# Four-row-tile mixing, larger loads, 512-column down products and new engine orders in a mixed FFN block

**Profiler page.** The page is one execution under the profiler, slowest core; times in us unless marked ns, Lnnn a source line. Parts: engine busy times, 40 slices in busy tenths (PEclk is TensorE's granted clock), DMA queues, the critical chain, the costliest instruction groups (busy, mean ns, idle before and its releaser), DMA issues.

```text
span 86.7 us, 1047 instructions
## 1 busy us (share of the span) xinstructions
PE 80.7 (93%) x399; PEld 66.5 (77%) x399; DVE 66.0 (76%) x84; ACT 35.2 (41%) x49; POOL 2.6 (3%) x7
## 2 busy tenths in 40 slices
PE   3992899999999999999999999999999999999980
PEld 1330898898888876888888889888889999998850
DVE  0039947599339969999999999989999999950150
ACT  0194449990696173439744235045574000000000
POOL 7400000000000000000000000000000000000000
PEclk9999759999999999999999999999999999999999
DMA  0989995000000000000000000000000000033033
GB/s 16 350 237 386 387 395 225 0 0 8 0 0 0 0 0 0 0 0 0 0 0 0 11 0 0 0 4 0 0 0 0 0 8 0 0 123 119 0 121 121
DMA packets 3685, 5.44 MB, mean 63 GB/s; under 512 B 320, under 2 KB 2368, under 8 KB 3680
## 3 DMA queue, kind: packets, MB, share of 16 engines
q1 hardware_dynamic: 2816, 4.20, 13.8%
q10 hardware_dynamic: 816, 1.05, 3.4%
q0 software_dynamic: 48, 0.13, 0.6%
HBM read 4.33 MB, written 1.05 MB: 62 GB/s over the span
## 4 chain that ended last, share of the span: by engine, by line
PE 62%; DVE 17%; ACT 11%; DMA 4%; POOL 2%; issue 1%; POOLq 0%; DVEq 0%
PE bank L453 29%; PE bank L496 12%; PE bank L493 10%; PE y_banks L496 4%; PE y_banks L438 4%; DVE h L303 4%; DMA h<-in_L_cond_weights,cond_sb 4%; PE y_banks L493 3%; DVE far L325 3%; ACT up_hl L201 2%; DVE up_hl L290 2%; ACT gate_hl L201 2%; DVE h L280 2%; DVE gate_hl L290 2%; ACT a L223 2%; ACT y_hl L205 2%
## 5 line engine op out<-in xcount | busy, mean ns | idle before, releaser
L453 PE MATMUL bank<-y_hl,up_hl 128*128 128x512 f32 x96 | 24.3, 390 | 0.0
L453 PE MATMUL bank<-y_hl,gate_hl 128*128 128x512 f32 x84 | 21.7, 394 | 0.1
L453 PEld LDWEIGHTS bank<-y_hl,up_hl 128*128 128x128 f32 x96 | 18.0, 188 | 3.9
L453 PEld LDWEIGHTS bank<-y_hl,gate_hl 128*128 128x128 f32 x84 | 15.4, 188 | 3.8 <-DVE h L303 0.8
L223 ACT ACTIVATE a<-h 128x512 f32<-128x512 f32 x16 | 10.0, 628 | 11.5 <-DVE h L303 11.5
L216 ACT ACTIVATE silu<-bank 128x512 f32<-128x512 f32 x16 | 9.3, 590 | 9.4 <-PE bank L453 9.4
L303 DVE TENSOR_TENSOR h<-bank,silu 128x512 f32<-128x512 f32 x16 | 11.0, 687 | 1.6 <-ACT silu L216 1.5
L496 PE MATMUL bank<-down_raw,h 128*128 128x256 f32 x48 | 10.9, 379 | 0.0
L351 DVE SCALAR_TENSOR_TENSOR h<-count,h 128x512 f32<-128x512 bf16 x16 | 10.2, 686 | 0.1
L496 PEld LDWEIGHTS bank<-down_raw,h 128*128 128x128 f32 x48 | 8.9, 190 | 1.1
L493 PE MATMUL bank<-down_hl,h_hl 128*128 128x256 f32 x72 | 9.7, 290 | 0.0
(11 more groups left out here) (33 smaller groups left out, 66.2 us busy)
## 6 DMA issues: line engine op xcount, KB each, us to landing
up_raw<-in_L_ffn_w_up SPq DMA_DIRECT2D x2, 512.0 KB, 5.6
down_raw<-in_L_ffn_w_down SPq DMA_DIRECT2D x1, 1024.0 KB, 9.2
out<-x_sb SPq DMA_DIRECT2D x8, 128.0 KB, 1.7
x_sb<-in_x ACTq DMA_DIRECT2D x1, 512.0 KB, 3.5
gate_raw<-in_L_ffn_w_gate ACTq DMA_DIRECT2D x2, 256.0 KB, 4.1
gate_raw<-in_L_ffn_w_gate SPq DMA_DIRECT2D x1, 512.0 KB, 5.6
x_sb<-in_x SPq DMA_DIRECT2D x1, 512.0 KB, 7.2
cond_sb<-in_itok_B SPq DMA_DIRECT2D x1, 0.1 KB, 1.6
```

What stands on the lines that cost most here:

```text
L453: last = nc.tensor.matmul(dst, w_hl[w][:, s, q, k, j], y_hl[:, m, half, k], start=i == 0, stop=i == len(terms) - 1)
```

**Starting point.**

| | before |
|---|---|
| median of 3 runs | 88.34 us |
| lowest and highest | 87.0 and 88.56 us |
| span of the profiled execution | 86.7 us |
| TensorE matmul busy | 80.7 us (93%), 399 matmuls |
| VectorE busy | 66.0 us (76%) |
| ScalarE busy | 35.2 us (41%) |
| GpSimd busy | 2.6 us (3%) |
| on the chain that ended last | TensorE 62%, VectorE 17%, ScalarE 11%, DMA 4% |

**Reference program.**

```python
y = einsum('bct,bcd->bdt', x, weights[conditions])       # x (32, 32, 256), weights (200, 32, 32)
h = silu(y @ w_gate) * (y @ w_up)                        # w_gate, w_up (256, 1024)
h_sparse = h with the 2 largest |h| kept of each 4 neighbours along the 1024
out = x + h_sparse @ w_down                              # w_down (1024, 256)
```

**Patch.** The host now lays x, the weights and the table out so that each partition reads contiguous pieces (x and gate of 4 KB), and takes a transposed output. The gather fetches 128 rows of 1 KB in place of 32 of 4 KB, after an addition on VectorE that makes the row numbers. Mixing multiplies four 32-row tiles separately, without block diagonals, in 64 products per half with 32 columns each. The down products have the weights as stationary operand and 512 tokens as columns; all four units are split into high and low parts. The low parts of the down weights and of units 0 and 1 are made by ScalarE writing the negated value and an accumulating DMA adding the original, while units 2 and 3 keep VectorE. All down products stand behind the last pair. The second mixing moves from before pair 2 to before pair 3, with the ring turned by a place; the comparisons are smaller and placed one by one, and the ScalarE and VectorE orders are written out. The output is four pieces of 256 KB in place of eight of 128 KB.

The core of it (lines taken out of the old helpers are in the kernel above, except for mixing):

```diff
+        hs = [h[:, 0], h[:, 1], raw_w[1].rearrange("p q k n -> p (q k n)").rearrange("p (j t) -> p j t", j=M), h[:, 0]]
+        a_even = sb("a_even", [P, M, TH], f32)
+        a = [a_even[:], x_sb.rearrange("p g t -> p (g t)").rearrange("p (j t) -> p j t", j=M)]
+        xt_sb = raw_w[0].rearrange("p q k n -> p (q k n)").rearrange("p (k t) -> p k t", k=KT)
+        mix_row = h[:, 1, 0, 0:D8 * C]
+        mix_w = h[:, 1, 1, 0:NG * D]
...
+        PLACES = [4, 6, 0]
+        MIX_BANKS = [0, Y_BANK]
+        MIX_PAIR = 3
...
+        def place(n):
+            return n % RING if n < MIX_PAIR else (n - MIX_PAIR + 1) % RING
...
+        def mixed_y(half, k, end):
+            y = banks[:, MIX_BANKS[half]:MIX_BANKS[half] + NB, 0:KT * P]
+            return y.rearrange("p r (k n) -> p k r n", k=KT)[:, k:end]
...
         @block.sync
         def _(sp):
+            sp.dma_start(cond_sb[:], cond).then_inc(cond_in, 16)
+            sp.dma_start(x_sb[:, 0:GH, :], x[:, 0:GH, :]).then_inc(x_in[0], 16)
+            sp.dma_start(raw_w[0][:, 0], w_gate[:, 0]).then_inc(w_in[0][0], 16)
+            sp.wait_ge(w_in[0][0], 16)
+            sp.wait_ge(mix_in, 16)
+            sp.dma_start(raw_w[1][:, 0], w_up[:, 0]).then_inc(w_in[1][0], 16)
+            sp.wait_ge(w_in[1][0], 16)
+            sp.dma_start(x_sb[:, GH:NG, :], x[:, GH:NG, :]).then_inc(x_in[1], 16)
+            sp.dma_start(raw_w[0][:, 1], w_gate[:, 1]).then_inc(w_in[0][1], 16)
+            sp.dma_start(raw_w[1][:, 1], w_up[:, 1]).then_inc(w_in[1][1], 16)
+            sp.dma_start(down_raw[:], w_down).then_inc(down_in, 16)
+            sp.wait_ge(w_hi, GATE_PIECES_END)
+            sp.wait_ge(w_lo, GATE_PIECES_END)
+            sp.dma_start(xt_sb, x_t).then_inc(xt_in, 16)
+            for i, (half, k) in enumerate(OUTPUTS):
+                cols = slice(half * TH, (half + 1) * TH)
+                sp.wait_ge(out_done, i + 1)
+                sp.dma_start(out[:, k, cols], xt_sb[:, k, cols]).then_inc(stored, 16)
+            sp.wait_ge(stored, 16 * len(OUTPUTS))
         @block.gpsimd
         def _(pool):
             nc.gpsimd.memset(warm[:], 0.0).then_inc(warm_zero, 1)
+            pool.wait_ge(rows_done, 1)
             nc.gpsimd.indirect_dma_start(
+                out=mix_row, out_offset=None, in_=table,
+                in_offset=bass.IndirectOffsetOnAxis(ap=rows_sb[:], axis=0),
                 engine_sem=gather_sent,
             ).then_inc(mix_in, 16)
+            def low_down(q):
+                pool.wait_ge(down_neg, q + 1)
+                pool.dma_start(down_hl[:, LO, q].rearrange("p j t -> p (j t)"), down_raw[:, q],
+                               accum_op=ALU.add).then_inc(down_lo_sent[q], 16)
+            def low_h(u, j, end):
+                pool.wait_ge(h_neg, parts_until(u, j))
+                pool.dma_start(h_hl[:, u, LO, j:end], hs[u][:, j:end],
+                               accum_op=ALU.add).then_inc(h_lo_sent[u][j // 2], 16)
+            low_down(0)
+            low_down(1)
+            for u in range(SENT):
+                for j, end in PARTS[u]:
+                    low_h(u, j, end)
         @block.scalar
         def _(act):
...
+            def high_down(q):
                 act.wait_ge(down_in, 16)
+                nc.scalar.activation(down_hl[:, HI, q].rearrange("p j t -> p (j t)"), down_raw[:, q],
+                                     ACT.Copy).then_inc(down_hi, 1)
+            def negative_down(q):
+                act.wait_ge(down_in, 16)
+                nc.scalar.activation(down_hl[:, LO, q].rearrange("p j t -> p (j t)"), down_raw[:, q],
+                                     ACT.Copy, scale=-1.0).then_inc(down_neg, 1)
+            def high_h(u, j, end):
+                act.wait_ge(masked, M * u + end)
+                nc.scalar.activation(h_hl[:, u, HI, j:end], hs[u][:, j:end], ACT.Copy).then_inc(h_hi, 1)
+            def negative_h(u, j, end):
+                act.wait_ge(masked, M * u + end)
+                nc.scalar.activation(h_hl[:, u, LO, j:end], hs[u][:, j:end], ACT.Copy,
+                                     scale=-1.0).then_inc(h_neg, 1)
...
+            gate_silu(0)
+            gate_silu(1)
+            high_weights(*PIECES[4])
+            high_weights(*PIECES[5])
+            gate_silu(2)
+            high_y(*Y_PIECES[KT])
+            absolute(0)
+            absolute(1)
+            gate_silu(3)
+            absolute(2)
+            absolute(3)
+            gate_silu(4)
+            gate_silu(5)
+            high_down(0)
+            absolute(4)
+            gate_silu(6)
+            absolute(5)
+            negative_down(0)
+            gate_silu(7)
+            high_h(0, 0, 2)
+            absolute(6)
+            gate_silu(8)
+            absolute(7)
+            negative_h(0, 0, 2)
+            high_h(0, 2, 4)
...
+            def transpose_rows():
                 dve.wait_ge(mix_in, 16)
+                nc.vector.transpose(mix_w.rearrange("p (r e) -> p e r", e=D8),
...
+            def compare(u, j):
+                au = a[u % 2]
+                dve.wait_ge(abs_done, M * u + j + 1)
                 settle()
+                if j == 1:
+                    step(nc.vector.tensor_tensor(near[:, 0], au[:, 0], au[:, 1], ALU.is_ge))
+                else:
+                    step(nc.vector.tensor_tensor(far[:, j - 2::2], au[:, 0:2],
+                                                 au[:, j:j + 1].broadcast_to([P, 2, TH]), ALU.is_ge))
                 if j == 3:
...
+            def low_h(u, j, end):
+                dve.wait_ge(masked, M * u + end)
+                dve.wait_ge(h_hi, parts_until(u, j))
+                nc.vector.tensor_tensor(h_hl[:, u, LO, j:end], hs[u][:, j:end],
+                                        h_hl[:, u, HI, j:end].bitcast(f32), ALU.subtract).then_inc(h_lo, 1)
+            def output(i):
+                half, k = OUTPUTS[i]
+                cols = slice(half * TH, (half + 1) * TH)
+                dve.wait_ge(xt_in, 16)
+                dve.wait_ge(down_done, i + 1)
+                nc.vector.tensor_tensor(xt_sb[:, k, cols], down_bank(half, k), xt_sb[:, k, cols],
                                         ALU.add).then_inc(out_done, 1)
...
+            product(0)
+            product(1)
+            low_weights(4)
+            low_weights(5)
+            product(2)
+            low_y(KT)
+            compare(0, 1)
+            product(3)
+            compare(0, 2)
+            compare(0, 3)
...
+            product(15)
+            compare(3, 2)
+            compare(3, 3)
+            low_h(2, 0, 2)
+            sum_up(3)
+            low_h(2, 2, 4)
+            tally(3)
+            mask(3, 0)
+            mask(3, 1)
+            mask(3, 2)
+            low_h(3, 0, 1)
+            mask(3, 3)
+            low_h(3, 1, 2)
+            low_h(3, 2, 3)
+            low_h(3, 3, 4)
+            for i in range(len(OUTPUTS)):
+                output(i)
...
             def mixing(half):
+                pe.wait_ge(transposed, 1)
                 pe.wait_ge(x_in[half], 16)
                 if half > 0:
                     pe.wait_ge(y_lo, KT * half)
-                pe.wait_ge(diag_done, NB - 1)
-                pe.wait_ge(diag_last_done, 1)
+                    pe.wait_ge(h_done, 1)
                 for k in range(KT):
                     for i in range(GH):
                         g = half * GH + i
-                        last = nc.tensor.matmul(y_banks[:, k, i * P:(i + 1) * P],
-                                                x_sb[:, g, k * P:(k + 1) * P],
-                                                mix_diag[:, g].rearrange("p b d -> p (b d)"),
-                                                start=True, stop=True)
-                    last.then_inc(mixed, 1)
+                        for r in range(NB):
+                            rows = slice(r * C, (r + 1) * C)
+                            last = nc.tensor.matmul(mixed_y(half, k, k + 1)[:, 0, r, i * D:(i + 1) * D],
+                                                    x_sb[rows, g, k * P:(k + 1) * P],
+                                                    mix_w[rows, g * D:(g + 1) * D],
+                                                    start=True, stop=True)
+                last.then_inc(mixed, 1)
...
             def first_gates():
-                terms = [(s, m, k) for k in range(KT) for s, m in ((HI, HI), (LO, HI), (HI, LO))]
+                terms = [(s, HI, k) for k in range(KT) for s in (HI, LO)] + [(HI, LO, k) for k in range(KT)]
...
+            def down(u, k, members=range(M)):
+                half, q = UNITS[u]
+                pe.wait_ge(down_hi, q + 1)
+                pe.wait_ge(down_lo_sent[q], 16)
                 for j in members:
+                    for m, s in ((HI, HI), (HI, LO), (LO, HI)):
+                        if m == HI:
+                            pe.wait_ge(h_hi, parts_until(u, j))
+                        elif u < SENT:
+                            pe.wait_ge(h_lo_sent[u][j // 2], 16)
```

(229 more changed lines are left out.)

172 lines of the change are left out of this document (32 added, 140 removed).

**Estimate beforehand.** TensorE's work was taken to bound the kernel after the first mixing: 88.3 - 2.8 - 1.5 + 2.0 + 0.4 + 0.5 = 86.9 us. With 1.4 us back and some from contiguous splits, 85.0 us, range 81.5 to 89.5.

**Effect.** Run time went down by 4.3%.

| | before | after |
|---|---|---|
| median of 6 runs | 88.31 us (87.0 to 88.78) | 83.62 us (83.5 to 85.2) |
| ratio, 95% interval | | 0.957 [0.950, 0.965] |
| span of the profiled execution | 86.7 us | 81.8 us |

The kernel became faster, by 4.7 us at the median. The runs of both kernels lie at two levels of TensorE's granted clock, near 87.0 us (mean clock 1.00) and 88.5 us (0.98) before and near 83.6 us (1.00) and 85.2 us (0.98) after, with the profile before of the upper one and the profile after of the lower, and the ratio is taken over the faster runs of each.

The account below looks back on a forecast made before the run.

Parts of the forecast that it names:

- Down products: TensorE's down products: 96 split ones of 512 columns at 0.233 us take 22.4 us, not 25.2 us, 2.8 us less.
- Earlier start: Before the first mixing: a smaller transpose and no copies, partly offset by a longer gather, take 1.5 us off.
- One microsecond more for each mixing: Both mixings: 64 small products per half, allowed 1 us more in each half, +2.0 us in the sum.
- the rival that would have made the kernel slower: Mixings: small products do not overlap, 0.12 us each, 5.8 us more twice, about 96 us; slower had 0.16.
- The slow rate of the first mixing: First mixing: 0.21 us per product against 0.12 in the second half; if the earlier start spares it, 1.4 us return.
- Contiguous weight splits: Splits of the weights, now contiguous: they give some time too, no size stated.
- Way out: Last product to the end: 512 columns and 256 KB cost 0.4 us more.
- Stalls: VectorE's new list up to the last product is about as long as TensorE's; 0.5 us allowed for stalls.
- Low parts by DMA: Low parts made by DMA: claimed to have slack, no cost added.

**Why the prediction was right, and where it was off.**

The forecast was 85.0 us in a range of 81.5 to 89.5 us, faster; the kernel took 83.62 us. The main cause is what it named: from the first gate product on the kernel is TensorE's work, and the down products became 3.5 us cheaper (25.3 to 21.8 us). Between the two profiles, causes at the start add 2.6 us, of which 1.3 us are granted clock, and the way out takes 0.9 us back. At like clock the terms are -3.5 us for the down products, -1.3 us for the earlier start, -0.4 us for the gate and up products, +0.8 us for a new wait and +0.9 us for the way out. The forecast's total came out nearer than its terms: a cost of 2.0 us that did not come stood against gains that were put too low.

- **Down products, forecast -2.8 us: mechanism right, measured -3.5 us.** The forecast took 0.233 us for a 512-column split product, the slowest stretch of gate and up products before; another of its stretches had 0.228 us (5.47 us for 24), and the down products took 0.227 us. What carries the saving was not separated in advance. Putting units 1 and 3 back to float32 alone cost 3.0 us, and cutting 512 columns to 256 alone cost 1.3 us in these products. The split form matters more than the width: a 512-column float32 product is two instructions of 0.43 us, 0.86 us, three split ones are 0.68 us.
- **Earlier start, forecast -1.5 us: measured -1.27 us.** The transpose (0.66 us for 1.95) and the copies went nearly as forecast; the gather became 0.9 us longer and was issued 0.35 us later, behind the addition that makes its row numbers.
- **One microsecond more for each mixing, +2.0 us in the sum: this step failed.** Both take what the mixing before took at full clock, 2.03 and 1.92 us for 1.95. The four row tiles overlap: with the tiles one after the other the two mixings took 7.96 and 7.12 us, and the kernel 100.2 us. That is the rival that would have made the kernel slower (forecast about 96 us, from 0.12 us for each instruction); it is real, and only the order of the loops keeps it away. But a good part of its price is clock, which that forecast did not have: 4.6 us in the products behind the mixings, and an estimated 3 to 4 us in the mixings themselves. The Trainium skill ("TensorE: Matmul & The Clock Gate", "The mechanism", in its part on packing small matmuls) has weight loads overlap with running matmuls only in another row group. The two orders agree with that. The down products do not: with no row tiles at all, their weight loads were busy for 17.7 us and the products for 21.8 us of the same 21.8 us.
- **The slow rate of the first mixing, 1.4 us that might come back: it came back in the profile, 1.3 us.** It was the granted clock, 0.57 in that stretch, after 2.0 us without work. Four more warm-ups in the kernel before, nothing else changed, brought 88.5 us to 87.1 us, and its mixing to 2.04 us. So this part of the gain is no merit of the new mixing, and whether it comes is in part luck: two of the six runs of the kernel before took 87.0 us as they were, and against them the change gains 3.4 us. The changed kernel kept the clock in four of six runs with 16 warm-ups and in none of four with 12, for 2.7 us; its other two took 85.1 and 85.2 us with a mean clock below 0.98.
- **Contiguous weight splits "give some too", the last 0.5 us on the way to 85.0: no size was worked out, and none was found.** ScalarE's splits of the first weights fell from 1.11 us to 0.62 us (128x512), but TensorE was as busy in the first gate and up products before as after. The gate and up products and their gaps took 0.4 us less over the whole span, for a cause that stays open. No run here undid the load layout alone, nor the gather or the place of the second mixing.
- **Way out, forecast +0.4 us: measured +0.9 us.** The addition is 0.69 us for 0.42, and the larger transfers take 2.3 us for 1.7 at the median.
- **Stalls, forecast 0.5 us: measured 0.76 us, at another place.** VectorE's and ScalarE's new orders hold TensorE up nowhere between 10.6 and 78.3 us. The only wait is the one for the first high part of y, which now starts when all is mixed.
- **Low parts by DMA "have slack": right.** The last of them was issued at 53.93 us and the slowest landed 7.2 us after its issue, so by 61.1 us; TensorE came to that unit's down products at 62.0 us. With all low parts on VectorE the kernel took 89.5 us, 5.9 us more, of which 1.6 us were clock. The other 4.3 us are more than the 3.4 us that the whole change gains at like clock, so with VectorE's work in that order the accumulating DMAs are what makes it pay to split all four units.

**What to carry to other kernels.**

When one engine fills the span, price each form of its work by the rows before moving anything: three float32r terms were cheaper than one float32 product, and a DMA that accumulates can make their low parts when the vector engine has no room. Let products on row tiles of 32 take the tiles in turn: the same instructions in tile order took 7.96 us for 2.03 us, the clock's fall included. Look at the granted clock of the stretch before crediting a rewrite with a faster stage, and try a few more warm-up products first: that costs one number, and it kept the kernel before at 87.1 us in four of four runs, 1.4 of the 4.7 us between the medians.

**What the runs showed of the hardware.**

On one and the same tile at full clock, instructions of 32 rows and 32 columns began 0.11 us apart (12 in 1.52 us, the last of them 0.27 us long), as the 128x128 ones of the kernel before did (16 in 1.95 us, the last again 0.27 us long). So neither the 32 rows nor the 32 columns made an instruction cheaper; overlap of tiles is all the gain.

The clock can fall well after the idle stretch: with 12 warm-ups it was still 1.00 through the mixing that followed 1.23 us of idleness, and 0.50 from 10 us on. Idle time ahead alone does not tell: the block-diagonal kernel held the clock over 1.65 us of it after 19 warm-ups. And it can fall with none: with the tiles one after the other it went to 0.50 near 32.2 us, in a stretch without a gap since 16.62 us, after 4.6 us of 32-row products alone. What decides between these is not settled by these runs.

An accumulating DMA of 512 KB from SBUF to SBUF landed 4.5 to 7.2 us after its issue, beside TensorE's work and without slowing it: the 156 products over that stretch took 0.228 us each (35.58 / 156), and the down products behind them 0.227 us.
